# A state-space scan: quads of fills, GpSimd multiplies the fourth pair's state, and that state lies in three places in turn

**Profiler page.** The page is one execution under the profiler, slowest core; times in us unless marked ns, Lnnn a source line. Parts: engine busy times, 40 slices in busy tenths (PEclk is TensorE's granted clock), DMA queues, the critical chain, the costliest instruction groups (busy, mean ns, idle before and its releaser), DMA issues.

```text
span 2285.3 us, 41622 instructions
## 1 busy us (share of the span) xinstructions
PE 1997.3 (87%) x15732; PEld 1258.9 (55%) x15732; DVE 1430.2 (63%) x3744; ACT 897.7 (39%) x1526; POOL 190.5 (8%) x203
## 2 busy tenths in 40 slices
PE   4899897878876777899998549999999999979997
PEld 3577674555554555577675335444444444337776
DVE  5646446666576554332325739999999999943332
ACT  2444333444432343434433544444444444223332
POOL 1400000000001000000002410001001000000000
PEclk8899997888987888899999755555555555569999
DMA  5000021221202223000001541112111211200000
GB/s 179 1 1 0 0 61 40 61 61 23 84 0 61 62 61 66 23 1 0 0 1 49 150 86 43 41 44 45 41 47 40 48 42 43 79 31 5 5 5 5
DMA packets 172384, 93.33 MB, mean 41 GB/s; under 512 B 89312, under 2 KB 166032, under 8 KB 171408
## 3 DMA queue, kind: packets, MB, share of 16 engines
q1 hardware_dynamic: 171432, 91.08, 16.2%
q10 hardware_dynamic: 816, 0.39, 0.1%
HBM read 68.09 MB, written 22.96 MB: 40 GB/s over the span
## 4 chain that ended last, share of the span: by engine, by line
PE 47%; issue 26%; DVE 17%; DMA 5%; SPq 3%; POOL 2%; ACT 1%; DVEq 0%; POOLq 0%; ACTq 0%
PE bank L876 11%; PE bank L859 9%; PE bank L1296 6%; PE bank L1266 5%; DVE arena L1576 4%; PE bank L1282 4%; DVE arena L1569 3%; DVE arena L539 3%; DMA arena<-k_scr 2%; DMA arena<-arena 2%; PE bank L506 2%; PE bank L621 1%; SPq L778 1%; PE bank L1216 1%; PE bank L574 1%
## 5 line engine op out<-in xcount | busy, mean ns | idle before, releaser
L876 PEld LDWEIGHTS bank<-arena 128*128 128x128 f32 x3520 | 422.1, 198 | 56.6 <-issue 39.2
L876 PE MATMUL bank<-arena 128*128 128x128 f32 x3520 | 428.4, 282 | 16.1 <-DVE y L1094 14.5
L1402 ACT ACTIVATE arena<-bank 128x512 f32<-128x512 f32 x512 | 275.5, 596 | 372.0 <-PE bank L1266 371.5
L859 PE MATMUL bank<-normed_t,arena 128*128 128x512 f32 x896 | 412.3, 609 | 5.5 <-DVE arena L1023 4.4
L1569 DVE TENSOR_TENSOR arena<-arena 128x512 f32<-128x512 f32 x512 | 328.0, 681 | 37.5 <-ACT arena L1402 27.6
L1091 DVE SCALAR_TENSOR_TENSOR y<-bank,gates,y 128x128 f32<-128x128 f32 x480 | 135.1, 344 | 330.3 <-PE bank L876 327.9
L1576 DVE TENSOR_TENSOR arena<-bank,arena 128x512 f32<-128x512 f32 x512 | 328.0, 681 | 18.1 <-PE bank L1282 15.7
L1266 PEld LDWEIGHTS bank<-arena 18*128 18x128 bf16 x4096 | 200.6, 115 | 227.9 <-ACT arena L1402 150.1
L1266 PE MATMUL bank<-arena 18*128 18x64 bf16 x4096 | 264.5, 281 | 42.4 <-DMA arena<-dtp_scr 41.4
L1296 PE MATMUL bank<-arena 128*32 128x256 f32 x2048 | 276.8, 634 | 0.8 <-DVE arena L1576 0.8
L859 PEld LDWEIGHTS bank<-normed_t,arena 128*128 128x128 f32 x896 | 168.1, 195 | 187.7 <-issue 177.5
(11 more groups left out here) (282 smaller groups left out, 1940.5 us busy)
## 6 DMA issues: line engine op xcount, KB each, us to landing
arena<-q_scr SPq DMA_DIRECT2D x48, 192.0 KB
arena<-k_scr SPq DMA_DIRECT2D x48, 192.0 KB
arena<-dtp_scr SPq DMA_DIRECT2D x192, 48.0 KB
arena<-up_scr SPq DMA_DIRECT2D x128, 72.0 KB
arena<-bp_scr SPq DMA_DIRECT2D x128, 36.0 KB
arena<-in_f_up SPq DMA_DIRECT2D x2, 2048.0 KB
arena<-in_f_down SPq DMA_DIRECT2D x2, 2048.0 KB
q_scr<-arena SPq DMA_DIRECT2D x8, 384.0 KB, 2.5
```

Of the source, the lines that this page charges most:

```text
L859: pe.matmul(bank[:, u % 4, :], up[:, u * P:(u + 1) * P], normed_t[:, :], start=True, stop=True)\
L876: m = pe.matmul(bank[:, 4 + i % 2, t_ * D:(t_ + 1) * D], hidden(k, i, f, slice(t_ * P, (t_ + 1) * P)), down[:, (h0 + f) * D:(h0 + f + 1) * ...
L1402: act.activation(to, bank[:, fill_bank(f), :].rearrange("p (d x u) -> p x d u", d=8, u=2), ACT.Exp).then_inc(ss["decay"], 1)
```

**Old kernel.**

| what | before |
|---|---|
| three runs, us | 2276.34, 2287.57, 2291.12 (median 2287.57) |
| profiled execution, us | 2287.12, with a span of 2285.3 |
| DVE L1569 (multiply, 128x512) | x512, mean 681 ns |
| DVE L1576 (add, 128x512) | x512, mean 681 ns |
| PE L1266 (fill, 18x64) | x4096, mean 281 ns |
| PE L1282 (drive, 18x256) | x1024, mean 399 ns |
| PE L1296 (read-out, 128x256) | x2048, mean 634 ns |
| ACT L1402 (exponential, 128x512) | x512, mean 596 ns |
| POOL over the whole span | 190.5 us busy, 8% |

**Task.**

```python
dt = softplus(ssm[..., -1:] + dt_bias)          # [b, 256 steps, 256]
A = -exp(A_log)                                 # [256, 64]
def step(h, inp):                               # 256 steps, one after the other
    xt, Bt, Ct, dtt = inp
    A_bar = exp(A[None] * dtt[:, :, None])
    h = A_bar * h + dtt[:, :, None] * Bt[:, None, :] * xt[:, :, None]
    yt = einsum('bdn,bn->bd', h, Ct)
    return h, yt
y = (y + D * x_conv) * silu(z) @ W_out
```

**Modification.** The fourth pair's multiply moves from DVE to GpSimd, one 128x256 instruction a step (`decay_pair`). DVE keeps a multiply of 512 and one of 256 columns, and makes three adds, of 256 (fourth pair, first), 512 and 256 columns. The fourth pair's state has three places in turn, the other pairs' two. Fills are issued as quads: 32 matmuls over four row groups, in every second step (the even ones), instead of 16 over two row groups in each. The step sizes of the decays (`dt_mov`) have two places and are loaded in the first half of a chunk. The columns of C go through DRAM and come back chunk by chunk (`c_scr`, `c_in`). GpSimd's small jobs (`readers`, `rates`, `finish`) are placed at given steps between its multiplies. Small buffers move to make room. The diff, cut:

```diff
-        work = sb("work", [P, TILES, E])
-        work2 = sb("work2", [P, TILES, E])
-        hot1 = sb("hot1", [P, TILES, E])
-        hot2 = sb("hot2", [P, TILES, E])
+
+        route = sb("route", [P, 2 * P])
+        logits, sel, work, work2, hot1, hot2 = (route[:, n * TILES * E:(n + 1) * TILES * E].rearrange("p (t e) -> p t e", e=E)
+                                                for n in range(6))
         gates = sb("gates", [P, TILES, E])
...
-        dt_mov = at("dt_mov", [P, PAIRS * CH, DI // QD], BF16)
+        dt_movs = [at(n, [P, PAIRS * CH, DI // QD], BF16) for n in ("dt_mov", "dt_mov2")]
         u_mov = at("u_mov", [P, 2, 2 * SUB, DI], BF16)
         b_stat = at("b_stat", [P, 2, 2 * SUB, P], BF16)
         c_flat = at("c_stat", [P, CH * (P + 1)])
         c_diag = c_flat.rearrange("p (t x) -> p t x", x=P + 1)[:, :, 0:P].rearrange("p t (a e) -> p t a e", e=QUAD)
         c_raw = at("c_raw", [P, PAIRS, SEQ])
         hstate = at("h", [P, 2, PAIRS, DI])
-        gated, gated_t = at("gated", [P, DI]), at("gated_t", [P, HALVES, P])
-        xd_in, zs_in = at("xd_in", [P, DI]), at("zs_in", [P, DI])
+        h_fourth = [hstate[:, 0, 3, :], route[:, 0:DI], hstate[:, 1, 3, :]]
+
+        def state(s_, of):
+            return h_fourth[s_ % 3] if of == 3 else hstate[:, s_ % 2, of, :]
+
+
+        gated, gated_t = normed_t[:, 0:DI], normed_t[:, DI:2 * DI].rearrange("p (h d) -> p h d", h=HALVES)
+        xd_in, zs_in = (normed[:, 2 * n:2 * n + 2, :].rearrange("p a d -> p (a d)") for n in range(2))
...
-        def fills_by(tt):
-
-            return 2 * min(FILLS // 2, -(-FILLS // 2 * (tt + 1) // EARLY))
-
-        def fill_place(f):
-
-            two, n = divmod(f % FILLS, 2)
-            pair_of_groups, kb = divmod(two, FILLS // QD)
-            return 2 * pair_of_groups + n, kb
-
-        def fill_bank(f):
-
-            return f % 4
+
+        QUADS = FILLS // QD
+
+        def quads_by(tt):
+
+            return min(QUADS, tt // 2 + 1)
...
-            def fill_two(f):
-
-                c = f // FILLS
-                if f == 0:
+            def fill_quad(k):
+
+                c, kb = divmod(k, QUADS)
+                if k == 0:
                     pe.wait_ge(ss["a_moved"], AS_MOVED)
-                for dd in range(8):
-                    for n in range(2):
-                        dg, kb = fill_place(f + n)
-                        if dd == 0:
-                            if kb == 0:
-                                pe.wait_ge(ss[f"dt_in{dg // 2}"], 2 * 16 * PARTS * (c + 1))
-                            if f >= 4:
-                                pe.wait_ge(ss["decay"], f - 3 + n)
-                        rows = slice(QUAD * dg, QUAD * dg + ROWS_K)
-                        m = pe.matmul(bank[:, fill_bank(f + n), dd * 64:(dd + 1) * 64], a_stat[rows, kb * 8 + dd, :],
-                                  dt_mov[rows, :, kb * 8 + dd].rearrange("r (t a) -> r a t", a=PAIRS),
-                                      start=True, stop=True)
-                        if dd == 7:
-                            m.then_inc(ss["arg"], 1)
+                if kb == 0:
+                    pe.wait_ge(ss["dt_in"], QD * 16 * PARTS * (c + 1))
+
+                for of in ((0, 1), (2, 3)) if c == 0 else ((0, 1, 2, 3),):
+                    for dd in range(8):
+                        for dg in of:
+                            if k and dd == 0:
+                                pe.wait_ge(ss["decay"], QD * (k - 1) + dg + 1)
+                            rows = slice(QUAD * dg, QUAD * dg + ROWS_K)
+                            m = pe.matmul(bank[:, dg, dd * 64:(dd + 1) * 64], a_stat[rows, kb * 8 + dd, :],
+                                          dt_movs[c % 2][rows, :, kb * 8 + dd].rearrange("r (t a) -> r a t", a=PAIRS),
+                                          start=True, stop=True)
+                            if dd == 7:
+                                m.then_inc(ss["arg"], 1)
             def drive(s_):
...
-                                  hstate[:, s_ % 2, pair, :], start=tt == 0, stop=tt == CH - 1, skip_group_check=True)
+                                  state(s_, pair), start=tt == 0, stop=tt == CH - 1, skip_group_check=True)
                 m.then_inc(ss["y"], 1)
...
                 if c + 1 < NCH:
-                    for k in range(fills_by(tt - 1) if tt else 0, fills_by(tt), 2):
-                        fill_two((c + 1) * FILLS + k)
+                    for k in range(quads_by(tt - 1) if tt else 0, quads_by(tt)):
+                        fill_quad((c + 1) * QUADS + k)
                 if s_ + 1 < SEQ:
...
-            def decays(f):
-                c, k = divmod(f, FILLS)
-                act.wait_ge(ss["arg"], f + 1)
-                if k == 0:
+            def decays(k, dg):
+                c, kb = divmod(k, QUADS)
+                act.wait_ge(ss["arg"], QD * k + dg + 1)
+                if kb == 0 and dg == 0:
                     if c >= 2:
                         act.wait_ge(ss["h"], 2 * CH * (c - 1))
                     else:
                         for q in range(2):
                             act.wait_ge(ss[f"st_u{q}" if c else f"st{q}"], 16 * (PARTS if c else STORES) * 2)
-                dg, kb = fill_place(f)
-                k8 = dg * (FILLS // QD) + kb
+                k8 = dg * QUADS + kb
                 to = decay[c % 2].rearrange("p a t d u -> p (a t) (d u)")[:, :, 16 * k8:16 * (k8 + 1)].rearrange("p x (d u) -> p x d u", u=2)
-                act.activation(to, bank[:, fill_bank(f), :].rearrange("p (d x u) -> p x d u", d=8, u=2), ACT.Exp).then_inc(ss["decay"], 1)
+                act.activation(to, bank[:, dg, :].rearrange("p (d x u) -> p x d u", d=8, u=2), ACT.Exp).then_inc(ss["decay"], 1)
...
-                        decays((c + 1) * FILLS + k)
+                    for k in range(quads_by(tt - 1) if tt else 0, quads_by(tt)):
+                        for dg in range(QD):
+                            decays((c + 1) * QUADS + k, dg)
                 if c and tt == 5:
                     take_turned(c - 1)
...
             def readers(c, half):
                 lo = 8 * half
+                if half == 0:
+                    pool.wait_ge(ss["c_in"], 16 * (c + 1))
                 for b in range(PAIR):
                     n = slice(b * N_STATE, (b + 1) * N_STATE)
-                    at_ = c * CH + lo
                     if c or half or b:
                         pool.wait_ge(ss["cs"], 4 * c + 2 * half + b)
-                    pool.tensor_copy(c_diag[n, lo:lo + 8, :, b * CH], c_raw[n, :, at_:at_ + 8].rearrange("p a t -> p t a"))\
+                    pool.tensor_copy(c_diag[n, lo:lo + 8, :, b * CH], c_in[n, c % 2, :, lo:lo + 8].rearrange("p a t -> p t a"))\
                         .then_inc(ss["cs"], 1)
+            def rates(c):
+                pool.wait_ge(ss["t_var"], c + 1)
+                pool.tensor_tensor(t_rstd[:, :], t_var[:, :], minus_half[:, 0:1], ALU.pow).then_inc(ss["t_rstd"], 1)
+
             def finish(c):
-                pool.wait_ge(ss["t_var"], c + 1)
-                pool.wait_ge(ss["cs"], 4 * min(c + 1, NCH - 1) + 4)
-                pool.tensor_tensor(t_rstd[:, :], t_var[:, :], minus_half[:, 0:1], ALU.pow).then_inc(ss["t_rstd"], 1)
                 if c == 0:
                     pool.wait_ge(ss["x_moved"], XS_BACK)
...
             pool.wait_ge(ss["u_steps"], u_step(GROUPS - 1, "round2"))
+            def decay_pair(s_):
+                c, tt = divmod(s_, CH)
+                if s_ == 0:
+                    pool.wait_ge(ss["chain"], CHAIN * GROUPS + 1)
+                if tt == 0:
+                    pool.wait_ge(ss["decay"], QD * QUADS * (c + 1))
+                if s_ >= 3:
+                    pool.wait_ge(ss["y"], s_ - 2)
+                if tt in (0, 3, 15):
+
+                    pool.wait_ge(ss["cs"], 4 if c == 0 and tt < 15 else 4 * c + (2 if tt == 0 else 4 if tt == 3 else 6 if c + 1 < NCH else 4))
+                if s_:
+                    pool.wait_ge(ss["h3"], s_)
+                pool.tensor_tensor(state(s_, 3), state(s_ + 2, 3), decay[c % 2][:, 3, tt // 2, :, tt % 2], ALU.mult)\
+                    .then_inc(ss["ah3"], 1)
+
             readers(0, 0)
-            for c in range(NCH):
-                if c:
+            readers(0, 1)
+            for s_ in range(SEQ):
+                c, tt = divmod(s_, CH)
+                decay_pair(s_)
+                if c and tt == 2:
                     pool.wait_ge(ss["y"], CH * c)
-                readers(c, 1)
-                if c:
+                    pool.wait_ge(ss["ah3"], s_ + 1)
+                    readers(c, 1)
+                if c and tt == 10:
+                    rates(c - 1)
+                if c and tt == 12:
                     finish(c - 1)
-                if c + 1 < NCH:
+                if c + 1 < NCH and tt == 14:
                     pool.wait_ge(ss["y"], CH * c + 8)
-                    if c:
-                        pool.wait_ge(ss["t_add"], c)
```

(84 more changed lines are left out.)

**Predicted.** TensorE (2.42 us a step) and DVE (2.41) were taken to hold the scan together, with TensorE deciding after the change. Steps -22, chunk-end overlap -8 and about 4 us back made 2287 - 26 = 2261 us, between 2215 and 2335.

**After the run.** The kernel now needs 1.6% less time.

| what | before | changed |
|---|---|---|
| runs on one chip, us | 2276.34 to 2291.12, median 2285.98 (4 runs) | 2246.07 to 2251.43, median 2249.65 (4 runs) |
| ratio changed / before | | 0.9842, 95% interval 0.982 to 0.9865 |
| span of the profiled execution, us | 2285.3 | 2249.6 |
| scan, from the second step's first add to the first job after the last step, us | 1362.98 to 2018.88 = 655.9 | 1367.94 to 1981.73 = 613.8 |
| the same by its 255 steps | 2.57 | 2.41 |

The changed kernel takes 1.6% less time. The scan is 42 us shorter; outside it the profiled executions differ the other way, by 6 us (1629.4 and 1635.8 us).

A forecast was written before the change was run, and what follows sets the result against it.

The forecast's parts named there:

- -22 us for the steps: Scan loop: the average step falls by 0.09 us to 2.32, which over 240 steps saves 22 us.
- -8 for better overlap at chunk ends: Jobs at chunk ends, costing 3 us a chunk on both engines, may overlap better by 0.5 us, 8 in all.
- +4 for the rest: GpSimd's other jobs and the start of the scan give about 4 us back.
- DVE's step: DVE in the scan: two instructions of 0.60 us and three of 0.33 make 2.20 us, 0.20 less.
- GpSimd's multiply was put at 0.9 us: GpSimd in the scan: 1.29 us for 512 columns, so about 0.9 for 256, beside DVE's two other adds.
- The cost of a fill over four row groups: TensorE's fills in the scan: four row groups bring each from 0.05 us to about 0.03.
- the even step's 2.45 us: TensorE in steps with fills: 1.0 + 0.9 + 0.55 = 2.45 us, averaged with the odd step's 2.2 to 2.32.
- The third place: Fourth pair's state in the scan: a third place frees GpSimd's multiply from the read-out; no size given.
- The strongest way to slower: Fills stay at 0.05 us each: even step 3.15 us, average 2.68, 65 us added, 2350 us.

**Why the prediction was right.**

The scan is a loop of 256 steps in 16 chunks. In each step DVE multiplies the state and adds to it what TensorE's drives (one kind of matmul) have made; TensorE then reads the state out, and beside this it does the fills, small matmuls that prepare the decays of the next chunk.

**The direction held, and the size in part by luck.** 2261 us were forecast, 26 below the 2287 of before, with a range of 2215 to 2335 and a chance of 0.52 for more than 1%; the kernel takes 2249.65 us, 1.6% or 36 us less than before. The main cause: the scan was held by TensorE and by DVE at once, each full for 2.41 us a step, and the change relieves both, so that a step takes 2.20 us where no job falls into it. The quads are 32 fills over four row groups in every second step in place of 16 over two in each. Each relief alone is worth almost nothing: with the old fills and GpSimd's multiply the kernel took 0.9971 of the time before, with the quads and all multiplies on DVE 0.9968, with both 0.9842. In the first of these TensorE kept 2.41 us from read-out to read-out, in the second DVE's four instructions did. The terms of the forecast were -22 us for the steps, -8 for better overlap at chunk ends and +4 for the rest; they turned out as about -54, +12 and +6. Two of them missed by 32 and by 20 us in opposite directions, and so the sum is only 11 us off.

**DVE's step, forecast at 2.20 us, was exact.** The sum was two instructions of 0.60 us and three of 0.33; in the changed kernel the first adds of two consecutive steps begin at 1503.57 and 1505.77 us. GpSimd's multiply was put at 0.9 us and takes 0.74, which mattered little: it still ends about when DVE's own multiplies begin.

**The cost of a fill over four row groups, forecast at about 0.03 us, was right,** a little high: 25 ns in the changed kernel, 49 before. That is the cost for each fill with two and with four row groups at work, so a row group takes a new fill about every 0.1 us either way, about as long as a fill's weight load lasts in the trace (115 ns on average). With the same 32 fills issued for two row groups first and then for the other two, the kernel took 0.9942 of the time before, and the fills stood 48 ns apart while one pair was at work and 24 ns once the second pair had begun. A long run on two row groups is not cheaper: 28 fills of the kernel before stood 53 ns apart. The Trainium skill (TensorE: Matmul & The Clock Gate, The mechanism) says that a weight load overlaps with running matmuls only where its row group differs. Each fill has its own weights, and the distances of 25 ns over four groups and 48 to 53 ns over two agree with that.

**The step that failed was the even step's 2.45 us taken as the length of that step.** TensorE did need 2.48 us from read-out to read-out there, but the average of 2.45 and 2.20 was the wrong sum. In the odd step TensorE has no fills and waits for DVE (0.34 us of idle time before the drives of one), so its next read-out begins 0.53 us before DVE's add; in the kernel before it began 0.12 us before it. The 0.28 us that the even step needs too much come out of that lead, which shrinks from 0.53 to 0.25 us and is won back in the odd step. Both kinds of step ran at about DVE's own time: on average over the chunks, 2.20 us with fills and 2.23 without, where no job falls into them. Over 255 steps that is 0.21 x 255 = 54 us, where 22 were forecast.

**The overlap of jobs with the steps went the other way in sum.** It was to gain 0.5 us a chunk. Before, the scan's 655.9 us were 255 x 2.41 plus 41 us of jobs; changed, the 613.8 us are 255 x 2.20 plus 53. So they cost 12 us more and not 8 less. The gain that was forecast did come: with the quads alone the jobs shrank to 639.5 - 255 x 2.41 = 25 us, and a chunk's first step, which had 32 fills before, went from 2.86 to 2.40 us (2.20 in the changed kernel). What the forecast left out is that GpSimd's multiply and DVE's can meet. At the start of a chunk both wait for ScalarE's last exponential and begin together (timeline of the changed kernel, start and length in us):

```profile
1516.63 0.69 DVE L1595 TENSOR_TENSOR arena<-arena 128x512 f32<-128x512 f32 x1 [0.31 <-ACT arena L1399]
1516.67 1.25 POOL L1483 TENSOR_TENSOR route<-arena 128x256 f32<-128x256 f32 x1 [2.63 <-ACT arena L1399]
1517.24 0.96 DVE L1595 TENSOR_TENSOR arena<-arena 128x256 f32<-128x256 f32 x1
```

They take turns. DVE's multiply of 512 columns started first and takes its usual 0.69 us; GpSimd's takes 1.25 and not 0.74; DVE's next, of 256 columns, takes 0.96 and not 0.43, and ends 0.28 us after GpSimd's has ended. With the wait of 0.31 us the first adds around this point are 3.16 us apart and not 2.20: 0.96 x 15 = 14 us over the scan. Both parts of the change are needed for it. With the old fills and GpSimd's multiply the same stretch took 2.28 us, as the last exponential came in time; with the quads and no multiply on GpSimd 2.49, where DVE's own step is 2.40. Once more in each chunk GpSimd's addition for the finished chunk meets DVE's multiply of 256 columns, which then takes 0.68 us.

**The third place was named for the right reason, and underrated.** The forecast said that it frees GpSimd from the read-out. With two places for the fourth pair's state GpSimd waited for the read-out, started 0.36 us later in the step looked at (0.93 us after DVE's first add, not 0.57) and met DVE's multiplies; the kernel then took 0.996 of the time before instead of 0.984, so without the third place three quarters of the gain are gone. GpSimd was far from busy in either case (0.74 us of a step): what counts is when it reads SBUF, not how much time it has. The Trainium skill (SBUF — State Buffer, Who interferes with whom) says that a DVE instruction with two inputs in SBUF contends with a GpSimd instruction that reads SBUF, and one with at most one such input, outside its two-port modes, does not. The rows agree: DVE's multiplies, both inputs in SBUF, go from 684 and 473 ns on average to 724 and 538 when the third place is taken away, while its adds, one input in PSUM, stay at 675 to 681 ns for 512 columns.

**The strongest way to slower did not come.** It needed fills that stay at 0.05 us each; over four row groups they took 0.025.

**What to carry to other kernels.**

When two engines are both full in a loop, take each one's own time for the loop from the rows before valuing a relief of one: here either relief alone gave 0.3% and both gave 1.6%. Work moved to GpSimd should be timed to fall beside DVE instructions with an input in PSUM, and a spare buffer can be what allows that. When the load alternates between loop passes, compare the average of the lighter engine's need with the other engine's steady one, since slack of one pass is carried into the next; taking the larger of the two in each pass overstates the loop. The lead limits this: it was 0.53 us here, an even step that needed 0.28 us too much cost nothing, and with the two pairs of row groups one after the other, where an even step took TensorE 2.85 us, 0.65 above DVE's, the kernel lost 1%.

**What the runs showed of the hardware.**

- DVE and GpSimd multiplies that both have their inputs in SBUF take turns. Started together, DVE's first took its usual 0.69 us, GpSimd's 1.25 instead of 0.74 and DVE's second 0.96 instead of 0.43. Started 0.34 us before DVE's, GpSimd's took its usual 0.73 and DVE's pair 1.32 instead of 1.02. DVE's adds with an input in PSUM kept their 0.68 us on average for 512 columns, though GpSimd's multiply ran beside them.
- Matmuls of 18 rows by 64 columns, each with its own weights, follow each other at 25 ns over four row groups and at 48 to 53 ns over two, in short runs and in one of 28, all at the granted clock of 0.50 (1.2 GHz). TensorE starts matmuls out of the program's order (the starts fit row groups that differ, which the records do not name): a drive that stands behind 16 fills in the program started at 1369.23 us, and the last fills after 1369.34.
- The granted clock stayed at 0.50 through the scan whether TensorE was busy for 535.36 us (the kernel before) or 510.88 us (the changed kernel) of the 540 us from 1410 to 1950.
